# Gated cross-attention on eight cores: maxima spread by one fp32r product, and new orders of work on all queues

## The chip, the cores and the metric

The kernel runs on all 8 cores of one Trainium2 chip, one program for all, with other inputs on each. The metric is the device time of the slowest core in microseconds (us). Three runs before the change took 391.25, 392.49 and 392.76 us; the median is 392.49.

## The reference

A layer with two gated residual steps over x (4 batches, 256 tokens, 512 channels) and a context of 1601 rows of 512 channels per batch:

```python
q = (layernorm(x) @ Wq + bq)         # 32 heads of 128, 4 query heads per key head
k, v = split(ctx @ Wkv + bkv)        # 8 key heads of 128
o = softmax(q @ k.T / sqrt(128)) @ v # per head, over 1601 keys
x = x + tanh(g_xattn) * (o @ Wo + bo)
h = layernorm(x)                     # then a dense layer with a top-2 low-rank mixture
x = x + tanh(g_ffn) * (h @ W_base.T + b_base + mixture(h))
```

All of it is fp32. The attention's softmax subtracts the row's maximum first.

## The kernel before, in words

Each core has one batch and 128 of its tokens. Keys and values are projected anew on each core, key head by key head: a **group** g (0 to 7) is one key head with its 4 query heads, so a group's scores are 128 keys x 512 columns (4 heads x 128 tokens) per key tile, with 13 tiles (the last has 65 keys).

For precision each fp32 operand is split into two fp32r parts, hi (a copy) and lo (what the copy leaves), and a product is three matmuls, hi x lo, lo x hi, hi x hi (`product`, L1194 to L1202, whose matmuls are L1197, L1198 and L1199). ScalarE (ACT) makes most hi parts and copies scores out of PSUM (`evict`, L511); VectorE (DVE) makes most lo parts, the running maximum over score tiles (`running_max`, L828), subtracts the maximum (L840) and sums (L856); GpSimd (POOL) makes the lo parts of the probabilities (`p_lo`, L389) and, from group 1 on, splits the weights (L365, L368); SyncE (SP) issues every DMA.

The order of the work on each engine is written out by hand: every engine has its own list of steps per group, one list for even groups, one for odd ones, and one for the last two. The steps of group g (maximum, exponential, values, projection) lie between those of group g + 1 (keys, query, scores), so that TensorE (PE) has products while another engine works on what it needs next. Semaphores tie the lists together. An engine takes its list strictly in order, so a step that waits holds everything behind it.

The steps that matter here:

- `keys(g, c)`: keys of chunk c of the context (3 chunks of 384 rows, one of 449), 12 matmuls. `value_tile(pair, kt)`: values of key tile kt for two groups at once, 12 matmuls of 256 columns. `query(g)`: 12 matmuls of 512 columns. `scores(g, kt)` and `values(g, kt)`: 3 matmuls of 512 columns each. `scores` uses a ring of 3 PSUM banks and waits for the running maximum three tiles back; `p_hi` of tile kt uses a ring of 4 buffers and waits for `values` four tiles back.
- The row maximum: the running maximum has keys on partitions. `max_transposes` (L1296) turns it by four transposes (helper line L1246), `row_max` (L832) reduces along the free axis to one maximum per token and head, and `max_spread` (L1302) turns it back by four transposes of the broadcast maxima, so that each partition holds them in the free axis. `subtract_max` reads that bank.
- The start: SP issues the first key weights, the first value weights, four quarters of chunk 0, biases, x, two halves of chunk 1, the first query weights, and halves of chunks 2 and 3 (`load_ctx`, L297). `load_function_table` (L552) is ScalarE's first step; the table load stands behind its wait for a constant. PE starts with `keys(0, 0)`.
- `keep_warm(n)` (L1223) issues n transposes of the identity into a bank that nobody reads; the kernel has two of 16 near its end.

```python
def max_spread(g):
    pe.wait_ge(mr_s, g + 1)
    transposes([(bank(B_M)[:, h * TOK:(h + 1) * TOK], mrow[:, h:h + 1].to_broadcast([P, P]))
                for h in range(GQ)], mb_mm)
```

Of the kernel before, what the change touches and what calls it, by code (L numbers as in the profile page):

```python
# [49 lines left out]
CTX_PARTS = [DC] + [2] * (NCH - 1)  # L50
CTX_UNITS = [(c, i) for c in range(NCH) for i in range(CTX_PARTS[c])]
# [26 lines left out]
def build(nc, x, ctxT, g_xattn, g_ffn, Wq, biases_d, Wk, Wv, Wo, bo, WbT_d, b_base, RAT_d,  # L78
# [65 lines left out]
    mrow = sb("row_max", [P, GQ])  # L144
    csum = sb("column_sum", [P, QW])
# [36 lines left out]
    ctx_ld = [[sem(f"ctx_chunk{c}_part{i}_loaded") for i in range(CTX_PARTS[c])]  # L182
# [31 lines left out]
    mt_mm, mr_s, mb_mm = sem("max_transposed"), sem("row_max_ready"), sem("max_spread")  # L214
    sub_s, ex_s = sem("max_subtracted"), sem("exp_ready")
# [75 lines left out]
    def _(sp):  # L291

        def load_ctx(c, i):
            ks, (at, width, n) = ctx_part(c, i)[0], CHUNKS[c]
# [54 lines left out]
    def _(pool):  # L349
# [69 lines left out]
        for g in range(KVH - 2):  # L419
            if g % 2 == 0:  # L420
                split_wo(g, 0)
                for kt in range(0, 3):
                    p_lo(g, kt)
                split_wo(g, 1)
                for kt in range(3, 13):
                    p_lo(g, kt)
                split_wq(g + 2, 0)
                split_wk(g + 2)
                split_wq(g + 2, 1)
                split_wv(g // 2 + 1)  # L430
            else:
                for kt in range(0, 5):
                    p_lo(g, kt)
                split_wo(g, 0)
                for kt in range(5, 8):
                    p_lo(g, kt)
                split_wk(g + 2)
                split_wo(g, 1)
                for kt in range(8, 13):
                    p_lo(g, kt)  # L440
                for i in range(0, 2):
                    split_wq(g + 2, i)

        g = KVH - 2
        for kt in range(0, 2):
            p_lo(g, kt)
        split_wo(g, 0)
        for kt in range(2, 8):
            p_lo(g, kt)
        split_wo(g, 1)  # L450
        for kt in range(8, 13):
# [16 lines left out]
    def _(act):  # L468
        def ctx_hi(c, i):
            ks, n = ctx_part(c, i)[0], CHUNKS[c][2]  # L470
            act.wait_ge(ctx_ld[c][i], 16)
# [111 lines left out]
        for i in range(2, 4):  # L583
            ctx_hi(*CTX_UNITS[i])
        first_wv_hi(1)
        for i in range(4, 6):
            ctx_hi(*CTX_UNITS[i])
        v_hi(0, 0)
        k_hi(0, 0)
        x_hi()  # L590
        for i in range(0, 3):
            first_wq_hi(i)
        ctx_hi(*CTX_UNITS[6])
        first_wq_hi(3)
        ctx_hi(*CTX_UNITS[7])
        k_hi(0, 1)
        v_hi(0, 1)
        q_copy(0)
        ctx_hi(*CTX_UNITS[8])
        tanh_gates()  # L600
        q_hi(0)
        v_hi(0, 2)
        k_hi(0, 2)
        ctx_hi(*CTX_UNITS[9])
        for kt in range(0, 4):
            evict(0, kt)
        k_hi(0, 3)
        for kt in range(4, 12):
            evict(0, kt)
        v_hi(0, 3)  # L610
        evict(0, 12)

        for g in range(KVH - 2):
            if g % 2 == 0:
                k_hi(g + 1, 0)
                q_copy(g + 1)
# [4 lines left out]
                q_hi(g + 1)  # L621
# [983 lines left out]
```

## Time and profile before

| | us |
|---|---|
| median of three runs | 392.49 |
| the profiled execution, whole | 392.68 |
| its span on the slowest core (core 3), first to last instruction | 391.1 |
| spans of the eight cores | 388.0 to 391.1 |
| TensorE busy | 371.1 |
| GpSimd busy | 264.1 |
| VectorE busy | 284.6 |
| ScalarE busy | 229.8 |

The span is what the trace sees of one core; the time adds what lies around it. Busy time counts an engine's instructions, not its waits. Matmuls overlap, so their durations add up to more than their time: what one costs in a stream is read from the distance between starts. PE is the matmul, PEld the weight load beside it.

### The profile page before, as it was taken

What the parts mean: (1) busy time and instruction counts of PE and PEld (TensorE: products, weight loads), DVE (VectorE), ACT (ScalarE), POOL (GpSimd) and SP (SyncE); (2) the same over time, 40 slices, a digit from 0 to 9 for tenths busy, and PEclk for the clock granted to TensorE, in tenths of its full rate; (3) what the DMA queues carried; (4) which work ended last, traced back from release to release, by engine and by line L of the source; (5) the groups of instructions that cost most, each with busy time, mean ns of one, the idle gap of its engine ahead of it and who ended that gap; (6) DMA issues with size and microseconds to landing.
All of it is one profiled execution on the core that took longest, in us unless ns stands there. A gap on an engine that the chain in (4) does not pass through costs nothing.

```text
span 391.1 us, 7257 instructions; the slowest of 8 cores (388.0 to 391.1 us)
## 1 busy us (share of the span) xinstructions
PE 371.1 (95%) x2055; PEld 317.4 (81%) x2055; DVE 284.6 (73%) x433; ACT 229.8 (59%) x389; POOL 264.1 (68%) x203
## 2 busy tenths in 40 slices
PE   0899999999999999999999999999999999989986
PEld 0899698868988898978988888887988889858772
DVE  1676669866886459876887459876898379989852
ACT  2466547952876418853776519754676538868610
POOL 0204807787579937798489837799397938999901
PEclk9999999999999999999999999999999999999999
DMA  6953021023400051012300052012300030080000
GB/s 171 315 203 109 28 107 28 1 55 109 134 2 2 2 214 28 1 55 108 115 22 2 0 175 69 3 54 71 146 28 2 1 109 2 7 292 1 3 0 28
DMA packets 7207, 27.38 MB, mean 70 GB/s; under 512 B 1152, under 2 KB 2176, under 8 KB 4992
## 3 DMA queue, kind: packets, MB, share of 16 engines
q1 hardware_dynamic: 7168, 26.92, 20.7%
q8 instruction: 18, 0.29, 0.3%
q14 instruction: 21, 0.17, 0.1%
HBM read 26.65 MB, written 0.26 MB: 69 GB/s over the span
## 4 chain that ended last, share of the span: by engine, by line
PE 86%; DVE 4%; issue 3%; ACT 3%; DMA 2%; SPq 1%; POOL 0%; DVEq 0%; ACTq 0%; POOLq 0%
PE psum L1197 28%; PE psum L1198 26%; PE psum L1199 26%; PE psum L1246 4%; DMA x_in<-in_x 2%; DVE running_max L828 1%; PE psum L1529 1%; ACT pT_hi L550 1%; ACT scoresT L511 1%; ACT scoresT L534 1%; SPq L301 0%; POOL pT_lo L389 0%; PE psum L1524 0%; DVE v_lo L816 0%; DVE acc L889 0%
## 5 line engine op out<-in xcount | busy, mean ns | idle before, releaser
L389 POOL TENSOR_TENSOR pT_lo<-scoresT,pT_hi 128x512 fp32r<-128x512 f32 (+1 forms) x104 | 132.4, 1298 | 60.7 <-ACT pT_hi L550 60.6
L511 ACT ACTIVATE scoresT<-psum 128x512 f32<-128x512 f32 (+1 forms) x104 | 60.7, 596 | 33.7 <-PE psum L1199 23.7
L828 DVE TENSOR_TENSOR running_max<-psum,running_max 128x512 f32<-128x512 f32 (+1 forms) x88 | 60.4, 687 | 23.2 <-ACT scoresT L511 19.2
L550 ACT ACTIVATE pT_hi<-scoresT 128x512 fp32r<-128x512 f32 (+1 forms) x104 | 62.1, 625 | 10.2 <-PE psum L1199 8.6
L840 DVE TENSOR_TENSOR scoresT<-scoresT,psum 128x1024 f32<-128x1024 f32 (+1 forms) x64 | 62.0, 1011 | 6.7 <-PE psum L1246 6.7
L856 DVE TENSOR_TENSOR psum<-psum,scoresT 128x512 f32<-128x512 f32 x88 | 61.1, 694 | 5.0 <-DVE psum L856 0.5
L534 ACT ACTIVATE scoresT<-scoresT 128x1024 f32<-128x1024 f32 (+1 forms) x64 | 56.5, 895 | 9.6 <-DVE scoresT L840 9.3
L1197 PE MATMUL psum<-wv_hi,ctx_lo 128*128 128x256 f32 (+1 forms) x208 | 59.5, 286 | 0.5 <-DVE wv_lo L927 0.5
L1199 PE MATMUL psum<-wv_hi,ctx_hi 128*128 128x256 f32 (+1 forms) x208 | 58.8, 283 | 0.0
L1198 PE MATMUL psum<-wv_lo,ctx_hi 128*128 128x256 f32 (+1 forms) x208 | 58.8, 283 | 0.0
L1197 PE MATMUL psum<-ctx_hi,wk_lo 128*128 128x384 f32 (+1 forms) x128 | 46.9, 367 | 10.7 <-DVE ctx_lo L788 10.3
L1197 PE MATMUL psum<-q_hi,k_lo 128*128 128x512 f32 (+1 forms) x104 | 42.7, 410 | 2.8 <-DVE running_max L828 2.8
L1198 PE MATMUL psum<-ctx_lo,wk_hi 128*128 128x384 f32 (+1 forms) x128 | 45.0, 351 | 0.0
L1199 PE MATMUL psum<-ctx_hi,wk_hi 128*128 128x384 f32 (+1 forms) x128 | 44.7, 350 | 0.0
L1197 PE MATMUL psum<-pT_hi,v_lo 128*128 128x512 f32 (+1 forms) x104 | 42.0, 404 | 0.4 <-POOL pT_lo L389 0.3
L1197 PEld LDWEIGHTS psum<-wv_hi,ctx_lo 128*128 128x128 f32 (+1 forms) x208 | 39.0, 188 | 2.6 <-issue 1.0
L1198 PE MATMUL psum<-q_lo,k_hi 128*128 128x512 f32 (+1 forms) x104 | 41.0, 394 | 0.0
L481 ACT ACTIVATE k_hi<-psum,biases 128x384 fp32r<-128x384 f32 (+1 forms) x32 | 18.9, 590 | 37.6 <-PE psum L1199 37.5
L1199 PE MATMUL psum<-q_hi,k_hi 128*128 128x512 f32 (+1 forms) x104 | 41.0, 394 | 0.0
L1198 PE MATMUL psum<-pT_lo,v_hi 128*128 128x512 f32 (+1 forms) x104 | 41.0, 394 | 0.0
L1199 PE MATMUL psum<-pT_hi,v_hi 128*128 128x512 f32 (+1 forms) x104 | 40.8, 392 | 0.0
L1198 PEld LDWEIGHTS psum<-wv_lo,ctx_hi 128*128 128x128 f32 (+1 forms) x208 | 39.2, 188 | 1.6
(142 smaller groups left out, 709.1 us busy)
## 6 DMA issues: line engine op xcount, KB each, us to landing
wq_raw<-in_Wq SPq DMA_DIRECT2D x8, 1024.0 KB, 5.2
wo_raw<-in_Wo SPq DMA_DIRECT2D x7, 1024.0 KB, 5.2
wk_raw<-in_Wk SPq DMA_DIRECT2D x8, 256.0 KB, 2.6
wv_raw<-in_Wv SPq DMA_DIRECT2D x4, 512.0 KB, 3.6
ctx_raw<-in_ctxT SPq DMA_DIRECT2D x4, 384.0 KB, 10.6
last_wo_raw<-in_Wo SPq DMA_DIRECT2D x1, 1024.0 KB, 7.0
WbT<-in_WbT SPq DMA_DIRECT2D x1, 1024.0 KB, 9.2
ctx_raw<-in_ctxT SPq DMA_DIRECT2D x2, 449.0 KB, 13.1
```

Source lines behind the costliest of these rows:

```text
L389: pool.tensor_tensor(lo[0:n, :], sT[0:n, kt, :], f32(hi[0:n, :]), ALU.subtract)\
L481: act.activation(kh[0][:, valid], bank(k_bank(g, c), n), ACT.Identity, bias=bk[:, g:g + 1])\
L511: act.activation(sT[0:n, kt, :], bank(kt % S_RING)[0:n, :], ACT.Copy).then_inc(s_ev, 1)
L534: act.activation(part, part, ACT.Exp).then_inc(ex_s, 1)
L550: act.activation(p_slot(g, kt)[0][0:n, :], sT[0:n, kt, :], ACT.Copy).then_inc(p_hi_s, 1)
L828: dve.tensor_tensor(rmax[0:n, :], bank(kt % S_RING)[0:n, :], so_far, ALU.max).then_inc(mx_s, 1)
L840: dve.tensor_tensor(part, part, bank(B_M)[0:n, :].unsqueeze(1) .to_broadcast([n, len(STEPS[b]), QW]), ALU.subtract).then_inc(sub_s, 1)
L856: dve.tensor_tensor(sum_bank(g) if kt < KT - 1 else csum[:, :], sum_bank(g), sT[:, kt, :], ALU.add)\
L1197: nc.tensor.matmul(o, a[1], b[0], start=first, stop=False)
L1198: nc.tensor.matmul(o, a[0], b[1], start=False, stop=False)
L1199: ins = nc.tensor.matmul(o, a[0], b[0], start=False, stop=last)
L1246: ins = nc.tensor.transpose(o, source, ident[:, :])
```

## The change

Four things, on top of one another. The spread of the maxima becomes one fp32r matmul: VectorE multiplies the identity by the maxima (a diagonal per head, 128 x 512), and a matrix of ones times that gives each partition all maxima. The matrix of ones is made by ScalarE inside `load_function_table`, which moves from the front of ScalarE's list to a place behind `evict(0, 10)`. The context is loaded in two halves per chunk throughout, chunk 0 ahead of the value weights, and x behind the first half of chunk 1. PE gets 36 `keep_warm` transposes as soon as the identity is there. And the lists of all engines are written in another order, in the prologue, in even and odd groups, and in the last two.

The core of the diff (the reordered lists are cut to the places that the prediction speaks of):

```diff
+CTX_LOADS = 2
...
+    mdiag = sb("row_max_diagonal", [P, GQ, TOK], F32R)
+    ones = sb("ones", [P, P], F32R)
...
-            ks, (at, width, n) = ctx_part(c, i)[0], CHUNKS[c]
+            ks, (at, width, n) = slice(i * DC // CTX_LOADS, (i + 1) * DC // CTX_LOADS), CHUNKS[c]
...
         sp.dma_start(wk_raw[:, :, :], Wk[0]).then_inc(wk_ld, 16)
-        sp.dma_start(wv_raw[:, :, :], Wv[0]).then_inc(wv_ld, 16)
         for c in range(NCH):
-            for i in range(CTX_PARTS[c]):
+            for i in range(CTX_LOADS):
                 load_ctx(c, i)
+                if (c, i) == (1, 0):
+                    sp.dma_start(xin[:, :], x).then_inc(x_ld, 16)
             if c == 0:
+                sp.dma_start(wv_raw[:, :, :], Wv[0]).then_inc(wv_ld, 16)
                 sp.dma_start(biases[:, :], biases_d).then_inc(bias_ld, 16)
-                sp.dma_start(xin[:, :], x).then_inc(x_ld, 16)
...
             act.wait_ge(cst, 1)
+            act.activation(ones[:, :], half_neg[:, :].to_broadcast([P, P]), ACT.Copy, scale=-2.0).then_inc(ones_s, 1)
             act.activation(scrap[:, :], half_neg[:, :], ACT.Copy)
...
-        load_function_table()
         first_wk_hi()
+        for i in range(0, 4):
+            ctx_hi(*CTX_UNITS[i])
         for i in range(0, 2):
-            ctx_hi(*CTX_UNITS[i])
-        first_wv_hi(0)
...
+        for kt in range(4, 11):
             evict(0, kt)
+        load_function_table()
...
                .then_inc(mr_s, 1)
+            dve.wait_ge(mr_s, g + 1)
+            if g == 0:
+                dve.wait_ge(id_rdy, 2)
+            need(dve, mb_mm, g)
+            dve.tensor_tensor(mdiag[:, :, :], ident[:, :].unsqueeze(1).to_broadcast([P, GQ, TOK]),
+                              mrow[:, :].unsqueeze(2).to_broadcast([P, GQ, TOK]), ALU.mult).then_inc(md_s, 1)
...
         def max_spread(g):
-            pe.wait_ge(mr_s, g + 1)
-            transposes([(bank(B_M)[:, h * TOK:(h + 1) * TOK], mrow[:, h:h + 1].to_broadcast([P, P]))
-                        for h in range(GQ)], mb_mm)
+
+            pe.wait_ge(md_s, g + 1)
+            pe.wait_ge(ones_s, 1)
+            nc.tensor.matmul(bank(B_M), ones[:, :], mdiag[:, :, :].rearrange("p h t -> p (h t)"),
+                             start=True, stop=True).then_inc(mb_mm, 1)
...
+        pe.wait_ge(id_rdy, 2)
+        keep_warm(36)
+
         keys(0, 0)
-        for kt in range(0, 2):
+        for kt in range(0, 3):
             value_tile(0, kt)
         x_transposes()
-        for kt in range(2, 5):
+        keys(0, 1)
+        for kt in range(3, 6):
             value_tile(0, kt)
-        keys(0, 1)
         query(0)
-        value_tile(0, 5)
+        value_tile(0, 6)
         query_transposes(0)
```

In odd groups, POOL's list was five `p_lo`, a half of wo, three `p_lo`, wk, the other half of wo, five `p_lo`, wq; it is now

```python
split_wo(g, 0)
for kt in range(0, 3):
    p_lo(g, kt)
split_wk(g + 2)
for kt in range(3, 10):
    p_lo(g, kt)
split_wo(g, 1)
for kt in range(10, 13):
    p_lo(g, kt)
for i in range(0, 2):
    split_wq(g + 2, i)
```

and PE's list in odd groups, after maximum transposes, keys 0, spread, keys 1 and 2, query, keys 3 and query transposes, goes on with value tiles 0 and 1, scores 0 to 3, values 0 and 1, tile 2, values 2 to 4, tile 3, scores 4 and 5, values 5 and 6, scores 6, tiles 4 to 6, values 7 and the rest (before, values 0 and 1 came first, and tiles from scores 4 on). In even groups values 0 and 1 now come ahead of the first scores, and POOL splits the second half of wo behind its last `p_lo`. In the last two groups, PE's `row_sums` of group 6 move from behind the maximum transposes of group 7 to a place between scores 9 and 10, and VectorE's `accumulate` of group 6 moves ahead of the last `row_inverse`.

## Rows read from the trace of the kernel before

**Rows 1.** The page: the span, and each engine's busy time.

```profile
span 391.1 us, 7257 instructions; the slowest of 8 cores (388.0 to 391.1 us)
...
PE 371.1 (95%) x2055; PEld 317.4 (81%) x2055; DVE 284.6 (73%) x433; ACT 229.8 (59%) x389; POOL 264.1 (68%) x203
```

**Rows 2.** Windows: length, busy PE PEld DVE ACT POOL, clock, DMA share, GB/s.

```profile
10.00:20.00 10.00, 9.14 (x39) 8.69 (x40) 6.43 (x11) 3.89 (x8) 2.34 (x4) 1.00 0.97 317
...
95.00:140.00 45.00, 44.97 (x255) 39.09 (x254) 32.84 (x48) 27.14 (x46) 32.92 (x24) 1.00 0.14 44
140.00:185.00 45.00, 44.45 (x248) 38.27 (x247) 33.76 (x51) 26.92 (x46) 35.48 (x25) 1.00 0.24 82
...
340.00:350.00 10.00, 8.46 (x34) 5.16 (x33) 8.46 (x14) 8.48 (x16) 9.04 (x8) 1.00 0.78 262
```

**Rows 3.** Timeline (start, duration, instruction, [idle before <-releaser]): POOL and ScalarE, start.

```profile
1.38 1.28 ACT L554 ACT_TABLE_LOAD   x1 [1.38 <-POOL half_neg L351]
1.47 0.29 POOL L353 TENSOR_SCALAR_AFFINE_SELECT ident<-ident 128x128 f32<-128x128 f32 x1 [0.17 <-POOL ident L350]
...
4.46 0.63 ACT L558 ACTIVATE wk_hi<-wk_raw 128x512 fp32r<-128x512 f32 x1 [1.58 <-DMA wk_raw<-in_Wk]
...
8.76 0.52 ACT L472 ACTIVATE ctx_hi<-ctx_raw 128x384 fp32r<-128x384 f32 x1 [3.68 <-DMA ctx_raw<-in_ctxT]
...
29.47 0.60 ACT L487 ACTIVATE q_nat<-psum 128x512 f32<-128x512 f32 x1 [1.68 <-PE psum L1199]
```

**Rows 4.** Timeline: TensorE's first products.

```profile
10.31 0.66 PE L1197 MATMUL psum<-ctx_hi,wk_lo 128*128 128x384 f32 x1 [10.31 <-DVE ctx_lo L788]
...
13.97 0.52 PE L1199 MATMUL psum<-ctx_hi,wk_hi 128*128 128x384 f32 x1
...
15.04 0.55 PE L1197 MATMUL psum<-wv_hi,ctx_lo 128*128 128x256 f32 x1 [0.55 <-DVE wv_lo L927]
...
18.97 0.28 PE L1197 MATMUL psum<-wv_hi,ctx_lo 128*128 128x256 f32 x1
...
19.09 0.28 PE L1198 MATMUL psum<-wv_lo,ctx_hi 128*128 128x256 f32 x1
```

**Rows 5.** Timeline: VectorE on x.

```profile
13.01 0.69 DVE L932 BATCH_NORM_STATS2 stats<-x_in 128x6 f32<-128x512 f32 x1 [0.57 <-DMA x_in<-in_x]
...
15.83 0.75 DVE L944 TENSOR_SCALAR xn<-x_in,mean_var,rstd_scaled 128x512 f32<-128x512 f32 x1 [0.34 <-POOL rstd_scaled L376]
```

**Rows 6.** Timeline: TensorE near the end, after the last projection.

```profile
378.41 1.91 PE L1226 MATMUL psum<-ident 128*128 128x128 f32 x16
...
381.98 1.17 PE L1524 MATMUL psum<-RAT,f_xT 128*128 128x136 f32 x8 [0.41 <-ACT f_xT L774]
```

**Rows 7.** Timeline: row maximum and spread of group 3.

```profile
181.46 0.42 PE L1197 MATMUL psum<-ctx_hi,wk_lo 128*128 128x384 f32 x1
...
182.00 0.68 DVE L832 TENSOR_REDUCE row_max<-psum 128x4 f32<-128x512 f32 x1
...
183.65 0.60 PE L1246 MATMUL psum<-ident,row_max 128*128 128x128 f32 x4
...
184.35 0.69 DVE L840 TENSOR_TENSOR scoresT<-scoresT,psum 128x512 f32<-128x512 f32 x1 [1.68 <-PE psum L1246]
```

**Rows 8.** Timeline: the spread of group 7, and POOL's first low halves after it.

```profile
351.52 0.60 PE L1246 MATMUL psum<-ident,row_max 128*128 128x128 f32 x4
...
355.04 2.56 POOL L389 TENSOR_TENSOR pT_lo<-scoresT,pT_hi 128x512 fp32r<-128x512 f32 x2
```

**Rows 9.** Timeline: end of group 1, POOL's last split and TensorE's next query.

```profile
134.35 1.04 POOL L365 TENSOR_SCALAR wq_hi<-wq_raw 128x1024 fp32r<-128x1024 f32 x1
135.54 2.41 POOL L368 TENSOR_TENSOR wq_lo<-wq_raw,wq_hi 128x1024 fp32r<-128x1024 f32 x1
...
138.25 0.39 PE L1197 MATMUL psum<-wq_hi,xT_lo 128*128 128x512 f32 x1
...
141.00 0.38 PE L1246 MATMUL psum<-ident,running_max 128*128 128x128 f32 x2
```

More of the change, by code:

```diff
@@ L444, in _ @@
         g = KVH - 2
-        for kt in range(0, 2):
[L446 to L451, printed above, removed]
+        for i in range(0, 2):
+            split_wo(g, i)
+        for kt in range(0, 13):
             p_lo(g, kt)
@@ L959, in _ @@
             ctx_lo(*CTX_UNITS[i])
+        for i in range(0, 2):
+            first_wv_lo(i)
         x_stats()
@@ L1138, in _ @@
             normalise_last(i)
-        last_o_lo(0)
-        accumulate(g)
-        last_o_lo(1)
+        for i in range(0, 2):
+            last_o_lo(i)
         gated_base_bias()
@@ L1377, in _ @@
         keys(0, 3)
-        for kt in range(4, 11):
-            scores(0, kt)
-        value_tile(0, 7)
-        for kt in range(11, 13):
+        for kt in range(4, 13):
             scores(0, kt)
@@ L1428, in _ @@
                 max_spread(g)
+                for c in range(1, 3):
+                    keys(g + 1, c)
                 query(g + 1)
-                keys(g + 1, 1)
+                keys(g + 1, 3)
                 query_transposes(g + 1)
-                for c in range(2, 4):
-                    keys(g + 1, c)
+                for kt in range(0, 2):
+                    value_tile((g + 1) // 2, kt)
+                for kt in range(0, 4):
+                    scores(g + 1, kt)
                 for kt in range(0, 2):
@@ L1435, in _ @@
                     values(g, kt)
-                for kt in range(0, 2):
-                    scores(g + 1, kt)
+                value_tile((g + 1) // 2, 2)
                 for kt in range(2, 5):
                     values(g, kt)
-                for kt in range(2, 5):
+                value_tile((g + 1) // 2, 3)
+                for kt in range(4, 6):
                     scores(g + 1, kt)
-                for kt in range(0, 3):
+                for kt in range(5, 7):
+                    values(g, kt)
@@ L1443, in _ @@
+                scores(g + 1, 6)
+                for kt in range(4, 7):
                     value_tile((g + 1) // 2, kt)
-                scores(g + 1, 5)
-                value_tile((g + 1) // 2, 3)
-                scores(g + 1, 6)
-                for kt in range(5, 8):
+                values(g, 7)
+                scores(g + 1, 7)
+                for kt in range(8, 10):
                     values(g, kt)
-                scores(g + 1, 7)
-                value_tile((g + 1) // 2, 4)
+                row_sums(g)
@@ L1451, in _ @@
+                values(g, 10)
                 scores(g + 1, 8)
[L1452 to L1456 removed]
+                inverse_spread(g)
+                for kt in range(11, 13):
                     values(g, kt)
[L1458 to L1460 removed]
+                value_tile((g + 1) // 2, 7)
@@ L1461, in _ @@
+                for kt in range(9, 11):
+                    scores(g + 1, kt)
+                project(g, 0)
                 for kt in range(11, 13):
                     scores(g + 1, kt)
-                value_tile((g + 1) // 2, 7)
-                for h in range(0, 4):
+                for h in range(1, 4):
                     project(g, h)
@@ L1475, in _ @@
             keys(g + 1, c)
-        value_tile((g + 1) // 2, 8)
-        for kt in range(0, 2):
+        for kt in range(8, 10):
+            value_tile((g + 1) // 2, kt)
+        for kt in range(0, 3):
             scores(g + 1, kt)
-        value_tile((g + 1) // 2, 9)
-        scores(g + 1, 2)
         value_tile((g + 1) // 2, 10)
@@ L1484, in _ @@
             value_tile((g + 1) // 2, kt)
-        for kt in range(4, 13):
+        for kt in range(4, 10):
+            scores(g + 1, kt)
+        row_sums(g)
+        for kt in range(10, 13):
             scores(g + 1, kt)
@@ L1489, in _ @@
         max_transposes(g + 1)
-        row_sums(g)
         values(g, 2)
         max_spread(g + 1)
-        values(g, 3)
+        for kt in range(3, 9):
+            values(g, kt)
         inverse_spread(g)
-        for kt in range(4, 13):
+        for kt in range(9, 13):
             values(g, kt)
```

442 lines of the change are left out of this document (215 added, 227 removed).

## The prediction

> **What bounds the kernel now.** I read the page first: TensorE is busy for 371.1 of 391.1 us and no other engine for more than 73% [rows 1]. The profiled execution took 392.68 us, 1.6 beyond its span and 0.2 above the median of the three runs (392.49). Then the windows by stage and the start's timelines, to see where the 20 us without a product lie: 10.3 of them before the first product [rows 4], 0.03 to 0.55 in each 45 us of the group loop and 1.5 in 340 to 350 [rows 2]. So the loop is bound by products, and what is to be had lies at the start and near the end. (A measurement of this kernel tells about 0.5%, 2 us, from no change.)
>
> The timelines of the start say why. ScalarE starts to split the first key weights at 4.46 and then waits for the first quarter of the context until 8.76, since the value weights travel ahead of it [rows 3]. The first product starts at 10.31. It and its followers are slow: the twelfth key product, of 384 columns like all of them, starts 3.66 later, so they lie 0.33 apart (384 columns at 1.2 GHz take 0.32) [rows 4], where twelve later fit in 2.19 us, 0.18 each [rows 7]. Value products of 256 columns are 0.12 apart from 18.97 on [rows 4], so the level of 2.4 GHz came after some 8.5 us of products with one pause (the last key product starts at 13.97, the first value product at 15.04). The window's clock column reads 1.00 throughout and does not show this; the starts do. The slow level costs 12 x 0.14 = 1.7 for the keys and, for the 18 products from 15.04 to 18.97, 3.9 - 18 x 0.12 = 1.8; the pause costs 0.75. So the start holds 10.3 + 4.2 us.
>
> **The prologue, step by step.** PE gets 36 transposes of the identity before any data. The same ones at the end take 0.11 us each (sixteen in 1.91) [rows 6]. At the low level I take twice that. They start when the identity is ready, near 1.9 (POOL begins its last step at 1.47 and takes 0.29 [rows 3]). If they raise the level, and half of them run at each, they end at 1.9 + 18 x 0.22 + 18 x 0.11 = 7.8; if not, at 9.7.
>
> Landings: 704 KB (value weights, first quarter) took from 4.4 to 8.7, 164 KB a us. The window from 10 to 20 moves 317 [rows 2]. With the context's two halves (384 KB each) first, then the value weights (512), biases, a half of chunk 1, x, and the other half, these two rates put half 0 at 5.7 to 6.7, half 1 at 6.9 to 9.1, value weights at 8.6 to 12.2. I take 6.2, 8.0, 10.4. Now x has 384 KB more ahead of it; it was read at 13.01 [rows 5], and comes at 12.6 to 14.2; I take 13.4. SP issues two transfers fewer, and all well ahead of these landings.
>
> ScalarE: the table load (1.28 us) stood in the idle time before the weights [rows 3]; its first activation is now the split of wk, which waits for the DMA, so the load follows that wait: 4.44 to 5.72, wk split by 6.35, context parts at 6.9, 7.4, 8.6, 9.1. Its price is half a microsecond on the first part, covered by half 1. VectorE follows 0.6 behind each. So keys begin at 7.75, their fourth part at 9.8, and they end near 10.4 at full clock. The value weights, split at 11.1 and 11.7, give the first low half at 11.8: tiles 0 to 2 (twelve products of 0.12 each, 1.4 a tile) run from 11.9 to 16.1. x took 3.6 us from 13.01 to the end of its normalising at 16.6 [rows 5], so it is ready at 17.0, and PE waits a microsecond there. Then four transposes (0.44), keys of chunk 1 (2.1), three tiles (4.2), query (2.75): 26.7. Before, the copy of that query started at 29.47 [rows 3], with one tile less done (1.4). The gain is 30.9 - 26.7, less 0.2 for the copy's start behind its products: **4.0**. Fast landings and an early x give 5.3; x at 14.2 gives 3.2.
>
> **The spread.** Each group loses four transposes (4 x 0.11 = 0.44) for one product of 512 columns (0.23, twelve in 2.75 [rows 9]): 0.21 a group. VectorE gains a 128x512 product of identity and maxima; I price it as the 128x512 subtraction, 0.69 [rows 7]. It stands between row maximum and spread. In group 3 the maximum ends at 182.68 and the spread starts at 183.65, behind twelve key products: 0.1 + 0.69 + 0.1 end at 183.57, 0.08 before. Groups 0 to 6 repeat this, with 0.02 to 0.26 left, and VectorE idles there (1.68 in group 3). If that cover is gone, PE stops for what is missing. Seven groups give 1.4; I take **1.2**, between 1.4 and nothing.
>
> In the last group the cover is short: one value product follows the transposes, and the spread started at 351.52 [rows 8]; now row maximum and diagonal need 1.6 from the transposes' end against 0.7 of values, so PE stands 0.9, less 0.44 for the row-sum transposes, which move ahead into a wait on the running maximum. The exponentials come 0.7 later, but POOL's first low half of that group started only when POOL came free at 355.04 [rows 8], and now comes at 355.2 to 355.7. I charge **0.4**, between 0 and 0.9.
>
> **The loop's other orders** (ACT, DVE, POOL, PE) I cost at 0: the same instructions stand in the same loop, and PE's products hide them while each operand is ready. The bounds are a gain of 2.0 (0.5 from a 45 us window and the 1.5 of 340 to 350 [rows 2]) and the loss of the slower rival below. The ones (one activation) and the later copy stand between evictions of group 0, 0.5 us behind which a query of 2.75 still runs; the accumulate moved before the last row inverse falls into its wait. Both 0.
>
> **Sum:** 392.7 - 4.0 - 1.2 + 0.4 = 387.9 against the profiled execution; 0.2 less against the median, **387.8** rounded up, as another core may then be slowest (they spread from 388.0 to 391.1 [rows 1]).
>
> **Rivals.**
> *The transposes do not raise the clock* (0.22). For it: nothing in the trace shows transposes alone raising it. Against: at the end PE does only transposes and pauses from 378.41 to 381.98, and the eight products then starting take 1.17 us, of 136 columns twice, 0.11 each at 2.4 GHz and 0.23 at 1.2, which would make some 1.9 [rows 6]; but that shows holding, not raising. Here: keys at 9.7, twelve at 0.32 to 13.6; if the level rises 8.5 us after 9.7, 1.8 tiles run at 2.56 each and the rest at 1.4, to 19.9; transposes, keys, tiles and query end at 29.4. Gain 1.3: **390.4**. The Trainium skill, "TensorE: Matmul & The Clock Gate", Part 4 (PE-mode transpose), says that transposes don't engage the full clock in the way matmuls do; by that rule this case comes, and the warm-up only occupies PE.
>
> *Slower: POOL overruns in odd groups* (0.12). Before, POOL split the next wq until 137.95 and the query started at 138.25 [rows 9]: 0.3 left. Now values 0 stand behind four scores, 18.2 us after the group's first transposes (keys 8.8, query 2.75, two tiles 2.8, scores 2.8, transposes and spread 1.1), and low half 4 needs the slot that values 0 free, at 18.9. Behind it POOL has nine low halves of 1.28, a wo half and two wq halves of 3.6: 41.2, with waits for values 7 behind three tiles 42.8. The next query comes at 45.7: 2.9 left. That is the point: if the slot waits add over 2.9, the query waits, and in three odd groups. With 5.3 more it is 3 x 2.4 = 7.2: **395.0**. For it: the ring of four slots. Against: wo's first split now fills POOL's idle start.
>
> *The loop improves too* (0.16): landings fast (1.3) and 2.0 of the loop's and tail's idle gone: **384.5**.
>
> **How the numbers follow.** Forecast 0.50, by itself 385.8 to 389.8. Faster: nearly all of it and of the third, half of the first rival, 0.76; within 0.5%: 0.15; slower 0.09, most of the second. The range, 384.0 to 391.8, leaves out the second rival and the ends of the others.
>
> **What would show it.** Right: the first key product near 7.8 with starts 0.18 apart; one wait near 10.4 to 11.9 and one for x; the first maxima's transposes some 4 us before 51.5; one 512-column product per spread, not waited for in groups 0 to 6, and a wait of 0.9 in group 7. Wrong: key products 0.32 apart; wq splits ending at the query's start; PE idle over 0.6 us in a 45 us window of the loop.

## The result, and the profile after

The changed kernel takes **395.32 us** (median of seven runs) against 392.49: ratio 1.0081, 95% interval [1.0064, 1.0097]. It is slower, by 0.8%; the forecast was 387.8. Ratios and intervals, here and below, leave out executions in which the cores of one die show a lower granted clock than the others (one of these seven, 411.03), so that a ratio can differ a little from that of the two medians. The profiled execution took 395.22 us, with a span of 393.7 on its slowest core (core 3, as before).

The first and third line of the page, after (before: [rows 1]):

```profile
span 393.7 us, 7313 instructions; the slowest of 8 cores (390.3 to 393.7 us)
...
PE 374.6 (95%) x2067; PEld 318.9 (81%) x2067; DVE 295.8 (75%) x441; ACT 231.3 (59%) x390; POOL 265.7 (67%) x203
```

VectorE is busy 11.2 us longer. Eight diagonals at the forecast's 0.69 would be 5.5; they are 8.4 (four of 0.69 and four of 1.27 to 1.54), and the context's low parts have grown by 2.2.

To see where the time went, take two marks on TensorE's timeline: the start of the transposes of the maxima in group 0 and in group 7. Before, they start at 51.50 and 349.92 and TensorE ends at 387.75; after, at 50.08, 349.49 and 390.28. So the prologue and group 0's scores gain 1.42, the seven groups between lose 0.99, and the stretch behind group 7's maxima loses 2.96. The sum is +2.53. The forecast had -4.0, -1.2 and +0.4 for the three.

**The prologue worked as forecast, up to the query.** Windows of one microsecond, TensorE alone: length, its busy time with the instructions that start, clock, DMA share, GB/s.

```profile
2.00:3.00 1.00, 1.00 (x5) 1.00 0.83 197
...
4.00:5.00 1.00, 1.00 (x7) 1.00 1.25 323
5.00:6.00 1.00, 1.00 (x10) 1.00 0.67 98
6.00:7.00 1.00, 1.00 (x11) 1.00 1.07 226
```

TensorE runs nothing but warm-up transposes here. Five to seven of them start in a microsecond, then ten and eleven: they raised the level from 1.2 to 2.4 GHz by themselves, near 5.1 us, and the clock column does not show it. The Trainium skill, "TensorE: Matmul & The Clock Gate", Part 4 (PE-mode transpose), says that transposes don't engage the full clock; for these fp32 transposes the trace says otherwise.

Timelines of TensorE and of ScalarE at the start (before: [rows 3, 4]):

```profile
7.80 0.42 PE L1200 MATMUL psum<-ctx_hi,wk_lo 128*128 128x384 f32 x1 [0.17 <-issue]
...
9.75 0.41 PE L1200 MATMUL psum<-ctx_hi,wk_lo 128*128 128x384 f32 x1 [0.65 <-DVE ctx_lo L784]
...
11.75 0.36 PE L1200 MATMUL psum<-wv_hi,ctx_lo 128*128 128x256 f32 x1 [0.71 <-DVE wv_lo L929]
...
17.29 0.63 PE L1249 MATMUL psum<-ident,xn 128*128 128x128 f32 x4 [1.06 <-DVE xn L946]
...
27.13 0.60 ACT L490 ACTIVATE q_nat<-psum 128x512 f32<-128x512 f32 x1 [2.17 <-PE psum L1202]
```

The first key product starts at 7.80 (forecast 7.75), there are three waits, and the query's copy starts at 27.13 with one value tile more behind it: 29.47 - 27.13 + 1.4 = 3.7 gained. Of that 1.9 is gone again when the last keys of group 0 end. Timelines of VectorE and GpSimd, after:

```profile
32.86 5.08 DVE L784 TENSOR_TENSOR ctx_lo<-ctx_raw,ctx_hi 128x898 fp32r<-128x898 f32 x2
...
32.73 1.05 POOL L370 TENSOR_SCALAR wq_hi<-wq_raw 128x1024 fp32r<-128x1024 f32 x1 [15.98 <-DMA wq_raw<-in_Wq]
33.93 3.05 POOL L373 TENSOR_TENSOR wq_lo<-wq_raw,wq_hi 128x1024 fp32r<-128x1024 f32 x1
36.96 1.89 POOL L370 TENSOR_SCALAR wq_hi<-wq_raw 128x1024 fp32r<-128x1024 f32 x1
```

and the same work in the kernel before:

```profile
33.54 1.08 DVE L788 TENSOR_TENSOR ctx_lo<-ctx_raw,ctx_hi 128x898 fp32r<-128x898 f32 x1
34.96 1.84 DVE L788 TENSOR_TENSOR ctx_lo<-ctx_raw,ctx_hi 128x898 fp32r<-128x898 f32 x1 [0.34 <-ACT ctx_hi L472]
...
34.82 1.05 POOL L365 TENSOR_SCALAR wq_hi<-wq_raw 128x1024 fp32r<-128x1024 f32 x1 [18.52 <-DMA wq_raw<-in_Wq]
```

The context's last two low parts took 1.08 (GpSimd idle) and 1.84 (begun during a split). Now both meet GpSimd's splits and take 5.08 together; GpSimd's own instructions stretch too (3.05 for 2.40, 1.89 for 1.05). TensorE needs 3.93 us for the keys that wait for them, from 35.46, where it needed 2.45.

**The diagonal is short only where GpSimd is idle.** Timelines of VectorE, GpSimd and TensorE in groups 0 and 1, after (before, group 3: [rows 7]):

```profile
51.65 0.69 DVE L834 TENSOR_TENSOR row_max_diagonal<-ident,row_max 128x512 fp32r<-128x512 f32 x1 [0.17 <-DVE row_max L828]
...
91.70 1.29 DVE L834 TENSOR_TENSOR row_max_diagonal<-ident,row_max 128x512 fp32r<-128x512 f32 x1 [0.17 <-DVE row_max L828]
...
91.41 1.05 POOL L370 TENSOR_SCALAR wv_hi<-wv_raw 128x1024 fp32r<-128x1024 f32 x1
...
92.40 0.33 PE L1202 MATMUL psum<-ctx_hi,wk_hi 128*128 128x384 f32 x1
93.25 0.47 PE L1309 MATMUL psum<-row_max_diagonal,ones 128*128 128x512 f32 x1 [0.52 <-DVE row_max_diagonal L834]
```

In even groups GpSimd stands idle beside it, it takes 0.69 to 0.70, and the spread isn't waited for. In groups 1, 3 and 5, while GpSimd splits the next value weights, it takes 1.29, 1.48 and 1.27, and the spread starts 0.85 to 1.1 behind the product ahead of it, where 0.17 was usual: 2.4 us in the three.

**The last group.** Timelines of the same engines, then the window behind them with all engines (clock: third number from the end):

```profile
351.08 1.54 DVE L834 TENSOR_TENSOR row_max_diagonal<-ident,row_max 128x512 fp32r<-128x512 f32 x1 [0.17 <-DVE row_max L828]
...
351.05 1.04 POOL L370 TENSOR_SCALAR last_wo_hi<-last_wo_raw 128x1024 fp32r<-128x1024 f32 x1
...
356.13 3.83 POOL L394 TENSOR_TENSOR pT_lo<-scoresT,pT_hi 128x512 fp32r<-128x512 f32 x3 [1.26 <-ACT pT_hi L553]
...
350.42 0.40 PE L1202 MATMUL psum<-pT_hi,v_hi 128*128 128x512 f32 x1
352.88 0.47 PE L1309 MATMUL psum<-row_max_diagonal,ones 128*128 128x512 f32 x1 [2.07 <-DVE row_max_diagonal L834]
...
353.48 0.63 PE L1201 MATMUL psum<-pT_lo,v_hi 128*128 128x512 f32 x1
353.91 0.63 PE L1202 MATMUL psum<-pT_hi,v_hi 128*128 128x512 f32 x1
```

```profile
353.00:357.00 4.00, 4.00 (x11) 3.15 (x12) 3.90 (x7) 2.76 (x5) 2.74 (x2) 0.57 0.00 2
```

TensorE waits 2.07 (forecast 0.9). Then its products lie 0.43 apart in place of 0.23: the granted clock was half, 1.2 GHz, for 3.4 us. And GpSimd's first low half comes at 356.13, 1.26 after GpSimd was free, where before it began the moment GpSimd came free, at 355.04 [rows 8].

The half clock does not follow every such wait. Core 4 in the same execution (one of its products, then the same window):

```profile
352.37 0.47 PE L1309 MATMUL psum<-row_max_diagonal,ones 128*128 128x512 f32 x1 [2.06 <-DVE row_max_diagonal L834]
```

```profile
353.00:357.00 4.00, 4.00 (x20) 3.18 (x19) 4.00 (x5) 3.23 (x5) 2.75 (x3) 1.00 0.01 2
```

It waits as long, 2.06, and its clock stays at 2.4 GHz; core 0 is the same. On these two TensorE ends 39.85 and 39.86 after the start of group 7's maxima, on core 3 40.79. So 0.93 of the 2.96 lost there is the half clock, and the rest, some 2.0, is the longer chain.

### The profile page after: what moved, and what is told of

The parts are those of the page before. It is cut to its first block, busy times and chain, and to the rows that moved or that the text cites. A ratio compares the mean times of both kernels' runs of the same rounds, so it can differ in the third digit from the quotient of the medians.

```text
span 393.7 us, 7313 instructions; the slowest of 8 cores (390.3 to 393.7 us)
## 1 busy us (share of the span) xinstructions
PE 374.6 (95%) x2067; PEld 318.9 (81%) x2067; DVE 295.8 (75%) x441; ACT 231.3 (59%) x390; POOL 265.7 (67%) x203
## 4 chain that ended last, share of the span: by engine, by line
PE 73%; DVE 11%; issue 5%; DMA 4%; ACT 3%; POOL 1%; SPq 1%; DVEq 0%; ACTq 0%; POOLq 0%
PE psum L1200 23%; PE psum L1202 22%; PE psum L1201 22%; PE psum L1249 3%; DMA x_in<-in_x 2%; DMA wk_raw<-in_Wk 1%; DVE row_max_diagonal L834 1%; DVE scoresT L842 1%; DVE running_max L824 1%; DVE ctx_lo L784 1%; ACT scoresT L514 1%; PE psum L1543 1%; ACT pT_hi L553 1%; DVE psum L858 1%; PE psum L1309 1%
## 5 line engine op out<-in xcount | busy, mean ns | idle before, releaser
L842 DVE TENSOR_TENSOR scoresT<-scoresT,psum 128x1024 f32<-128x1024 f32 (+1 forms) x64 | 62.8, 1013 | 5.9 <-PE psum L1309 5.9
L1200 PE MATMUL psum<-wv_hi,ctx_lo 128*128 128x256 f32 (+1 forms) x208 | 58.6, 282 | 0.7 <-DVE wv_lo L929 0.7
L1201 PE MATMUL psum<-wv_lo,ctx_hi 128*128 128x256 f32 (+1 forms) x208 | 58.0, 279 | 0.0
L1200 PE MATMUL psum<-ctx_hi,wk_lo 128*128 128x384 f32 (+1 forms) x128 | 45.5, 355 | 2.1 <-DVE ctx_lo L784 1.9
L1201 PE MATMUL psum<-ctx_lo,wk_hi 128*128 128x384 f32 (+1 forms) x128 | 44.2, 345 | 0.0
L1200 PE MATMUL psum<-pT_hi,v_lo 128*128 128x512 f32 (+1 forms) x104 | 43.0, 414 | 0.3 <-POOL pT_lo L394 0.3
L1200 PEld LDWEIGHTS psum<-wv_hi,ctx_lo 128*128 128x128 f32 (+1 forms) x208 | 38.2, 184 | 2.4 <-issue 1.2
L1201 PEld LDWEIGHTS psum<-wv_lo,ctx_hi 128*128 128x128 f32 (+1 forms) x208 | 38.3, 184 | 1.4
L1202 PEld LDWEIGHTS psum<-wv_hi,ctx_hi 128*128 128x128 f32 (+1 forms) x208 | 38.2, 184 | 0.0
```

What stands on the lines that cost most here:

```text
L842: dve.tensor_tensor(part, part, bank(B_M)[0:n, :].unsqueeze(1) .to_broadcast([n, len(STEPS[b]), QW]), ALU.subtract).then_inc(sub_s, 1)
L1200: nc.tensor.matmul(o, a[1], b[0], start=first, stop=False)
L1201: nc.tensor.matmul(o, a[0], b[1], start=False, stop=False)
L1202: ins = nc.tensor.matmul(o, a[0], b[0], start=False, stop=last)
```

## The experiments

**Theory.** A VectorE instruction with both inputs in SBUF and a GpSimd instruction that reads SBUF hold each other up. The diagonal and the context's low parts are such instructions. **Rivals:** the new orders cost the time, not the spread; any VectorE work is slowed beside GpSimd; in the last group TensorE's wait and its clock are what costs.

Four experiments (e5 to e8) were timed on another chip, where the kernel before took 404.63 us and the profiles show stretches of 15.1 us at a granted clock of 0.81; they are compared with the kernel before on that chip, and read for their traces. On the chips of the others it took 391.9 to 392.3.

### One half of the change alone

e1 is the kernel before with the new loads, warm-up and prologue; e2 the kernel before with the new spread; e3 the changed kernel with the spread of before.

```diff
 e3 (e2 puts into the kernel before what e3 takes out)
-            pe.wait_ge(md_s, g + 1)
-            pe.wait_ge(ones_s, 1)
-            nc.tensor.matmul(bank(B_M), ones[:, :], mdiag[:, :, :].rearrange("p h t -> p (h t)"),
...
+            pe.wait_ge(mr_s, g + 1)
+            transposes([(bank(B_M)[:, h * TOK:(h + 1) * TOK], mrow[:, h:h + 1].to_broadcast([P, P]))
...
```

> The kernel before with the change's prologue alone (loads, warm-up, prologue orders; spread and loop lists as before). Theory (VectorE instructions with both inputs in SBUF stretch while POOL splits weights): the two low halves of context chunk 3 still meet POOL's first wq split and take some 2.5 us each, so only 1.0 to 1.5 us of the prologue's gain of 3.7 are left: 391.0 to 391.5. If the prologue's gain were complete: 388.5.

> The kernel before with the new spread alone. Theory (the diagonal stretches from 0.69 to 1.3 to 1.5 us in odd groups and in group 7, where POOL is splitting weights): TensorE waits at the spread 0.6 to 0.9 in groups 1, 3, 5 and over 1 in group 7; 393.5 to 395.0. Rival 1 (only the chain is longer by 0.7, the diagonal is 0.69 everywhere): waits only in group 7, 392.0 to 393.0. Rival 2 (the loss lies in the new orders of the loop): 391.0 to 391.5, the sum of eight spreads at 0.2 saved.

> The changed kernel with the four transposes of the maxima back, all new orders kept. Theory: the waits at the spread of groups 1, 3, 5 (0.7 to 0.9) and of group 7 (2.2, and 1.6 at half clock behind it) go, eight spreads cost 0.2 more: 390.5 to 392.0. Rival 2 (the orders): 395 to 397.

Measured on one chip (before: 392.01): e1 391.40, ratio 0.9981 [0.9966, 0.9997]; e2 402.81, 1.0255 [1.0229, 1.0282]; e3 390.69, 0.9959 [0.9943, 0.9976]. So the loss is the new spread's. The loop's orders gain 0.7 in time (391.40 to 390.69, the intervals overlap) and show more in the traces: from group 0's maxima to group 7's every core of e1 needs 298.5, the cores of e3 297.2 to 297.9, about 1.0 less. e2 missed its 393.5 to 395.0 by 8 us, but by the expected mechanism, as its traces show; VectorE, GpSimd and TensorE in its group 1:

```profile
93.18 2.75 DVE L842 TENSOR_TENSOR row_max_diagonal<-ident,row_max 128x512 fp32r<-128x512 f32 x1 [0.17 <-DVE row_max L836]
...
93.01 2.37 POOL L371 TENSOR_TENSOR wv_lo<-wv_raw,wv_hi 128x1024 fp32r<-128x1024 f32 x1
...
93.88 0.33 PE L1209 MATMUL psum<-ctx_hi,wk_hi 128*128 128x384 f32 x1
96.18 0.47 PE L1316 MATMUL psum<-row_max_diagonal,ones 128*128 128x512 f32 x1 [1.97 <-DVE row_max_diagonal L842]
```

There the diagonal starts 0.17 behind GpSimd's long step (2.37) in place of its short one (1.05), and ends 0.55 after that step does: 93.01 + 2.37 + 0.55 = 95.93. In the changed kernel the same sum is 91.41 + 1.05 + 0.53 = 92.99. It stands for the whole of the GpSimd instruction that it finds under way, and then does its work. Each core of e2 has three waits of about 2 us, in groups 1, 3 and 5; the half clock comes at two of them on its slowest core and at one on each of the others.

### Another engine, another form, another place

e4 makes the diagonal on ScalarE, four activations; e6 on VectorE with the maximum as a scalar operand; e7 leaves the row maximum in PSUM; e8 keeps GpSimd quiet while the diagonal is made.

```diff
 e4
+            for h in range(GQ):
+                ins = act.activation(mdiag[:, h, :], ident[:, :], ACT.Copy, scale=mrow[:, h:h + 1])
 e6
-            dve.tensor_tensor(mdiag[:, :, :], ident[:, :].unsqueeze(1).to_broadcast([P, GQ, TOK]),
...
+            for h in range(GQ):
+                ins = dve.tensor_scalar(mdiag[:, h, :], ident[:, :], mrow[:, h:h + 1], None, ALU.mult)
 e7
-            dve.tensor_reduce(mrow[:, :], bank(B_M).rearrange("p (h n) -> p h n", h=GQ), AX.X, ALU.max)\
+            dve.tensor_reduce(bank(B_M, GQ), bank(B_M).rearrange("p (h n) -> p h n", h=GQ), AX.X, ALU.max)\
...
-                              mrow[:, :].unsqueeze(2).to_broadcast([P, GQ, TOK]), ALU.mult)
+                              bank(B_M, GQ).unsqueeze(2).to_broadcast([P, GQ, TOK]), ALU.mult)
 e8
+                pool.wait_ge(md_s, g + 2)
                 split_wv(g // 2 + 1)
...
+        for kt in range(0, 4):
+            p_lo(g + 1, kt)
+        split_wo(g + 1, 1)
```

> The changed kernel with the diagonal made by ScalarE, four activations of 128x128 (some 0.2 to 0.3 each) with the maximum as scale. Theory: ScalarE does not stretch beside POOL, the four take about 1.0 in every group alike, waits at the spread are 0.3 or less in groups 0 to 6 and about 1.3 in group 7 without a fall of the clock: 391.0 to 392.5. Rival 1 (the longer chain alone): a chain of 1.0 in place of 0.69 to 1.5 leaves the time at 394.5 to 396.

> The changed kernel; the diagonal is made by four VectorE instructions of 128x128, each the identity times one maximum per partition as its scalar operand, so that only one tensor is read from SBUF. If two SBUF tensors are the condition: four times some 0.2 us, 0.75 to 0.85 in all, in every group alike, TensorE's waits at the spread below 0.35 in groups 1, 3 and 5 and near 1.5 in group 7; 391.5 to 393.0. If any VectorE read of SBUF, or a VectorE instruction with one input that takes both of its read ports, is held up beside GpSimd: the diagonal again above 1.2 in odd groups only, 395 to 397.

> The changed kernel; the row maximum is written to the first four columns of its own PSUM bank, so that the diagonal reads the identity from SBUF and the maxima from PSUM, otherwise the same instruction. Theory (two inputs in SBUF): 0.69 to 0.75 in all groups, also beside GpSimd's splits; waits at the spread below 0.25 in groups 1, 3 and 5, about 1.4 in group 7, perhaps without the fall of the granted clock; 391.0 to 392.5. Rival (any VectorE work is slowed beside those splits): 1.3 to 1.5 as in the changed kernel, 395 to 396.

> The changed kernel, its diagonal untouched; GpSimd waits until the diagonal of the odd group is made before it splits the next value weights, and splits the second half of the last output weights behind the first four low halves of group 7. Theory (GpSimd's splits beside it stretch the diagonal): 0.69 to 0.72 in groups 1, 3, 5 and 7, waits at the spread below 0.25 in 1, 3 and 5 and about 1.4 in 7; 391.0 to 392.8. Rival (something else in odd groups, such as VectorE's own order): 1.3 again, 395 to 396.

**e4** missed: 396.28, ratio 1.0095 [1.0066, 1.0125]. ScalarE's diagonal takes the same in all groups, group 1 for one:

```profile
91.12 1.28 ACT L588 ACTIVATE row_max_diagonal<-ident,row_max 128x128 fp32r<-128x128 f32 x4 [2.90 <-DVE row_max L841]
```

ScalarE isn't held up beside GpSimd, but 1.28 is over TensorE's cover in every group: the spread starts 0.5 to 0.7 late in groups 0 to 6 and 1.9 in group 7, with the half clock behind it on four of the eight cores.

**e6** is the worst of all, 421.97 against 404.63, 1.0434 [1.0400, 1.0467]; VectorE and GpSimd in group 1:

```profile
95.22 4.63 DVE L835 TENSOR_SCALAR row_max_diagonal<-ident,row_max 128x128 fp32r<-128x128 f32 x4 [0.17 <-DVE row_max L828]
...
95.22 1.04 POOL L370 TENSOR_SCALAR wv_hi<-wv_raw 128x1024 fp32r<-128x1024 f32 x1
96.42 2.34 POOL L373 TENSOR_TENSOR wv_lo<-wv_raw,wv_hi 128x1024 fp32r<-128x1024 f32 x1
98.72 1.04 POOL L370 TENSOR_SCALAR wo_hi<-wo_raw 128x1024 fp32r<-128x1024 f32 x1
```

In even groups the four took 0.87. Here they last until 99.85. One by one they took 1.13, 0.27, 2.38 and 1.09, and the first, third and fourth of them each end 0.08 or 0.09 behind the end of one GpSimd instruction (96.26, 98.76, 99.76): three of the four short ones each lost a turn. So "two inputs in SBUF" isn't the only condition; this form, with one, is blocked too.

**e7**, group 1, VectorE and GpSimd; the same instruction, in a split as before:

```profile
93.80 0.69 DVE L833 TENSOR_TENSOR row_max_diagonal<-ident,psum 128x512 fp32r<-128x512 f32 x1 [0.17 <-DVE psum L827]
...
93.33 1.04 POOL L369 TENSOR_SCALAR wv_hi<-wv_raw 128x1024 fp32r<-128x1024 f32 x1
```

0.69 to 0.70 in all eight groups, and the spread of groups 1, 3 and 5 starts 0.24, 0.34 and 0.44 behind the product ahead: theory. The time, 404.43 against 404.63, has no interval; the changed kernel wasn't timed on that chip. In group 7 the spread still starts 1.4 late, and the half clock follows on one of the eight cores, the slowest.

**e8** shows the same from the other side: the diagonal takes 0.69 in all groups, and the spread of groups 1, 3 and 5 starts 0.25 late at most. Its time, 407.59, ratio 1.0084 [1.0030, 1.0138], missed: the split of the last output weights, moved behind four low halves, held the fifth back, TensorE waited 2.85 us for it until 373.83, and 6.8 us at half clock came with it. That is a fault of the experiment's other edit.

The Trainium skill, "SBUF — State Buffer", Who interferes with whom, has the rule: a VectorE instruction with two SBUF inputs contends with a GpSimd instruction that reads SBUF, whichever starts first keeps the shared ports for all of its length and the other blocks, and a tensor with a scalar can run in a mode that takes both ports. The traces agree: the sums under e2, e6's turns, and e7's 0.69. The context's two low parts, shown under the result, agree from both sides: they and GpSimd's instructions end in turn, at 33.78, 34.72, 36.98, 37.94 and 38.85, each a little less than its own undisturbed length behind the other's end. In which mode e6's instructions ran, no row shows.

### The context's last parts

e5 is the changed kernel, and e11 the kernel e3, with GpSimd's first split behind the context.

```diff
         clear_score_tail()
+        pool.wait_ge(c_split, len(CTX_UNITS))
         for i in range(0, 2):
             split_wq(1, i)
```

> The changed kernel; GpSimd waits with its first split of query weights until VectorE has made the last low part of the context. Theory (a VectorE instruction with both inputs in SBUF and a GpSimd instruction that reads SBUF hold each other up): the two low parts of 128x898 take 1.1 to 1.2 us each (512 columns take 0.69, so 898 some 1.15) where they took 5.1 together, the wait ahead of the last keys of group 0 (1.4 us at 36.5) falls below 0.4, the first transposes of the maxima start near 49.0 in place of 50.08, and the whole takes about 1 us less than the changed kernel: 393.9 to 394.7. Rival (that wait has another cause, the landing of the context or ScalarE): low parts short, the wait still above 1, 395 to 396.

> The changed kernel with the four transposes of the kernel before in place of the diagonal and its product, and GpSimd's first split of query weights waiting for the last low part of the context. Theory (what the new prologue gained is given back between 27 and 40 us, 1.9 us of it, of which 1.5 ahead of the last keys of group 0 to VectorE's two low parts standing beside GpSimd's splits): these low parts 1.1 to 1.2 each, the wait ahead of those keys below 0.4 in place of 1.1, first maxima near 49.2, and 1 to 1.5 us less than the same kernel without the wait, whose ratio was 0.9959: 0.991 to 0.994. Rival (the gain is lost again in the loop whatever its cause): 0.995 to 0.997.

e5: 407.67 against 404.63, 1.0071 [1.0022, 1.0120], too wide to tell from the changed kernel's ratio. e11: **389.65** against 392.29, 0.9934 [0.9916, 0.9953], beside e3's 0.9959 [0.9943, 0.9976], as expected, though the intervals overlap. VectorE and GpSimd in e11:

```profile
33.13 2.09 DVE L781 TENSOR_TENSOR ctx_lo<-ctx_raw,ctx_hi 128x898 fp32r<-128x898 f32 x2
...
35.43 1.06 POOL L367 TENSOR_SCALAR wq_hi<-wq_raw 128x1024 fp32r<-128x1024 f32 x1 [18.40 <-DVE ctx_lo L781]
```

Both parts in 2.09 in place of 5.08, in e5 too; the keys take 2.45 again, and the first maxima start at 48.45: 3.05 earlier than before the change. GpSimd's first split starts 2.7 later, and TensorE's next query doesn't wait for it.

### The last group

e9 is the changed kernel once more; e10 gives its spread in group 7 three more value tiles as cover; e12 has all three remedies (maxima in PSUM, two tiles of cover, GpSimd's wait); e13 is the changed kernel with transposes in group 7 alone; e14 has e12's diagonal in groups 0 to 6, transposes in group 7, and the wait.

```diff
 e10
-        values(g, 2)
+        for kt in range(2, 6):
+            values(g, kt)
         max_spread(g + 1)
...
 e13
+            if g == KVH - 1:
+                pe.wait_ge(mr_s, g + 1)
+                transposes([(bank(B_M)[:, h * TOK:(h + 1) * TOK], mrow[:, h:h + 1].to_broadcast([P, P]))
+                            for h in range(GQ)], mb_mm)
+                return
```

> The changed kernel as it is, once more, so that the runs beside it can be set against it on the same chip: ratio to the kernel before 1.006 to 1.010, diagonals of 0.7 in even and 1.3 to 1.6 us in odd groups.

> The changed kernel with three more value tiles of group 6 between the transposes and the spread of group 7 (2.1 us more of products as cover), all else untouched. Theory (the wait of 2.2 us in group 7 and the fall of the granted clock that follows it cost 3 to 4 us of the 7 by which the forecast missed): diagonal still 1.5, the wait 0.1 to 0.4, no record of clock 0.5 near 353, ratio to before 0.998 to 1.001. Rival (the fall comes anyway at that place, or the later start of the exponentials is what costs): a fall remains, or the subtractions start no earlier and the last group's end stays within 1 us; ratio 1.004 to 1.009.

> The changed kernel with all three remedies at once: the row maximum left in PSUM, so that the diagonal has one input in SBUF; two more value tiles of group 6 as cover of the spread of group 7; GpSimd's first split waiting for the last low part of the context. Theory: diagonals 0.69 in all groups, no wait at a spread over 0.5, no fall of the clock in group 7, and the eight single products then save about 1.2 to 1.6 over the transposes: ratio to before 0.988 to 0.992, below that of the kernel with the transposes back and the same wait. Rival (one product is worth no more than the transposes once the stalls are gone): the two within 0.002 of each other.

> The changed kernel with the four transposes of the kernel before in group 7 alone, its diagonal left out there; groups 0 to 6 untouched. Theory (in the last group the diagonal lies on the chain maximum, subtraction, exponential, low half that sets the end, whether TensorE has cover or not): from the transposes of its maxima to TensorE's last instruction 37.9 us, as with transposes throughout, in place of 40.8, so about 2.9 less than the changed kernel: ratio to before 0.999 to 1.003, below the 1.006 of the kernel with more cover. Rival (what costs there is TensorE's wait and its clock, which the cover took away): 1.004 to 1.007.

> The diagonal with the maxima left in PSUM in groups 0 to 6, the transposes of the kernel before in group 7, and GpSimd's first split waiting for the last low part of the context. Theory: seven products at 0.28 in place of 0.44 save 1.1, longer waits in groups 1, 3 and 5 take back some 0.5, and the last group runs as with transposes: 0.5 to 0.8 less than the kernel with transposes throughout and the same wait (ratio 0.9934), so 0.990 to 0.993. Rival (the single product brings nothing even when nothing is held up): 0.9930 to 0.996.

From the timelines: when group 7's transposes of the maxima start, and how long after that GpSimd's first low half starts and TensorE ends (us; slowest core of each profile).

| kernel | us, ratio to before | group 7's maxima | low half after | TensorE's end after |
|---|---|---|---|---|
| before | 392.49 | 349.92 | 5.12 | 37.83 |
| changed | 395.32, 1.0081 | 349.49 | 6.64 | 40.79 |
| e10 cover | 394.79, 1.0060 [1.0044, 1.0077] | 348.73 | 6.66 | 39.88 |
| e12 all three | 390.91, 0.9960 [0.9945, 0.9975] | 346.98 | 5.79 | 39.01 |
| e13 transposes there | 392.75, 1.0015 [1.0000, 1.0030] | 349.63 | 5.11 | 38.19 |
| e14 PSUM, transposes there | 389.99, 0.9953 [0.9940, 0.9966] | 346.86 | 5.12 | 38.19 |
| e11 transposes throughout | 389.65, 0.9934 [0.9916, 0.9953] | 346.58 | 5.12 | 37.91 |

e9 repeats the change: 395.81, 1.0085 [1.0066, 1.0104]. e10 was expected at 0.998 to 1.001 and missed. TensorE and GpSimd in its group 7:

```profile
351.75 0.40 PE L1202 MATMUL psum<-pT_hi,v_hi 128*128 128x512 f32 x1
352.14 0.47 PE L1309 MATMUL psum<-row_max_diagonal,ones 128*128 128x512 f32 x1
...
355.39 2.56 POOL L394 TENSOR_TENSOR pT_lo<-scoresT,pT_hi 128x512 fp32r<-128x512 f32 x2 [1.23 <-ACT pT_hi L553]
```

The spread starts 0.39 behind the product ahead of it (0.23 is usual), and in group 7 no core shows the half clock, but GpSimd still stands 1.23 for the high half, and TensorE's end comes only 0.9 nearer: the 39.88 of the changed kernel's two cores without the half clock. Behind group 7's maxima no other group's products are left to fill in for long; the chain maximum, diagonal, spread, subtraction, exponential, low half sets the end, and cover on TensorE doesn't shorten it. e13 does (392.75, as expected): 2.6 of the 2.96 lost there come back. So the rival for the last group falls, but for its 0.9. e12's 39.01 parts the rest: with a diagonal of 0.69, cover and no half clock, 1.2 are still lost against 37.83 (e7, without the cover, ends at the same 39.0 on its seven cores without the half clock), and the stretch from 0.69 to 1.54 is worth the 0.9 between 39.01 and 39.88.

e12 and e14 answer what one product is worth where it isn't held up. e14, TensorE in group 1, start to start:

```profile
90.68 0.33 PE L1205 MATMUL psum<-ctx_hi,wk_hi 128*128 128x384 f32 x1
90.94 0.47 PE L1317 MATMUL psum<-row_max_diagonal,ones 128*128 128x512 f32 x1
91.25 0.34 PE L1203 MATMUL psum<-ctx_hi,wk_lo 128*128 128x384 f32 x1
```

It occupies 0.28 to 0.31, the transposes 0.44: about 0.15 a group. In odd groups it starts 0.1 to 0.25 late even so, 0.5 in the three. From group 0's maxima to group 7's e14 needs 298.50, e12 298.10 and e11, with transposes, 298.13; the medians of their eight cores are 297.31, 297.39 and 297.43. The expected half microsecond isn't there, and both e12 (0.988 to 0.992) and e14 (0.990 to 0.993) missed. Whether the diagonal's 0.69 on VectorE takes it back is open; at any rate the change of method is worth less than can be told here.

### The warm-up

e15 is e11 without it.

```diff
-        keep_warm(36)
```

> The kernel with transposes throughout and GpSimd's first split waiting (ratio 0.9934), without the 36 warm-up transposes. Theory (they raise the granted level before the first key product, and that is part of what the prologue gained): key products 0.32 to 0.34 apart, the level rising some microseconds into the first values, the first maxima 1 to 2.5 later, ratio 0.996 to 1.000. Rival (TensorE waits for the context's parts there in any case, and the level would have risen soon enough): at most 0.5 later, 0.992 to 0.9945.

390.89 against 391.87, 0.9975 [0.9965, 0.9985]. TensorE:

```profile
8.54 0.66 PE L1191 MATMUL psum<-ctx_hi,wk_lo 128*128 128x384 f32 x1 [8.54 <-DVE ctx_lo L781]
...
9.32 0.52 PE L1193 MATMUL psum<-ctx_hi,wk_hi 128*128 128x384 f32 x1
9.64 0.52 PE L1191 MATMUL psum<-ctx_hi,wk_lo 128*128 128x384 f32 x1
...
14.85 0.28 PE L1193 MATMUL psum<-wv_hi,ctx_hi 128*128 128x256 f32 x1
14.96 0.28 PE L1191 MATMUL psum<-wv_hi,ctx_lo 128*128 128x256 f32 x1
```

The keys run 0.32 apart, and full speed comes at some 14.9. Yet the first maxima start at 48.97, only 0.5 after e11's, and the medians of the eight cores are the same (48.2): with the warm-up TensorE waits there for the context, the value weights and x, and slow products fill those waits. By the ratios (0.9975 and 0.9934, against two sets of runs of the kernel before) it is 1.6. The time is not all in the spans: it exceeds the longest core's by 1.5 to 3.0 in e15's runs, by 1.5 or 1.6 in those of every other experiment, and the longest span itself is 388.6 in the median, against 388.0 in e11. The ratio falls where the theory put it, the delay where the rival did: the warm-up is worth 0.5 us at most up to the first maxima, the runs show 1.2 to 1.6 in the whole, and what the part outside the spans comes from is open.

## Why the prediction was wrong

Three terms missed, the prologue's by 2.6, the spread's by 2.2 and group 7's by 2.6: 7.3 of the 7.5 us between 387.8 and 395.32. The collision of VectorE with GpSimd has a part in all three; in group 7 the longer chain and the half clock come on top.

**The prologue's step held, its cover did not.** Warm-up, landings, first product and the query's copy came as worked out: 3.7 of the forecast 4.0. The prediction counted them to the query and carried them to the end, and that step failed: 1.42 were left at group 0's maxima. Between the query and there 2.3 were lost, 1.5 of it at the last keys and 0.4 at the scores behind them, both gone in e11, which keeps 3.05: VectorE's queue, moved forward, met GpSimd's first split.

**The spread, the failed step: "I price it as the 128x512 subtraction, 0.69".** This is the term whose working broke. The size holds only beside an idle GpSimd. The subtraction reads PSUM and SBUF, the diagonal SBUF twice; the nearest row was the context's low part (1.08 and 1.84), not the subtraction. With 0.02 to 0.26 of cover left, 0.6 to 0.8 more is a wait each time, and the prediction itself said that TensorE then stops: -1.2 became +0.99 up to group 7, and would have been some 2 without the 1.0 that the orders gained. Even at 0.69 the spread came 0.1 to 0.25 late in odd groups. The product, too, takes 0.28 to 0.31, not 0.23.

**Group 7: 0.4 charged, 2.96 lost.** The diagonal was 1.54 there, the wait 2.07, the half clock behind it (0.93) unforeseen. The chain was mis-sized too: the prediction let GpSimd's late start hide most of the delay, with a first low half at 355.2 to 355.7, 5.3 to 5.8 after group 7's maxima. It came after 6.64, and in e12 with the predicted 0.69 after 5.79, where 1.2 were still lost.

**The loop's orders at 0** gained some 1.0 between the marks (e1 against e3), within the bound of 2.0. **Rivals:** the transposes did raise the clock; GpSimd didn't overrun, the last split of group 1 ends at 136.39 and its query starts at 137.46, with no wait; the third's time didn't come, though its gain in the loop did. The slower result came from a mechanism that was no rival; that the second rival's 395.0 lies beside the measured 395.32 is luck. Set against e11 by the two marks, on the slowest cores: 1.63 up to group 0's maxima, 1.26 in the seven groups, 2.89 behind them, in all 5.8; measured 395.32 or 395.81 less 389.65, 5.7 to 6.2.

## What to carry to other kernels

Before pricing a new VectorE instruction by a row, match where its inputs lie, and look at what GpSimd runs at each place where it will stand: the same instruction was 0.69 or 2.75 us. In these runs an operand left in PSUM kept it clear of GpSimd, and a split that could wait cost nothing to move. Where the last group drains, count the chain and not TensorE's cover, and follow a prologue's gain past the next engine that it makes collide.

## What was not expected of the hardware

Four VectorE instructions of 128x128 with a scalar operand took 0.87 us alone and 4.63 beside GpSimd's splits. Transposes alone raised TensorE to 2.4 GHz. At the wait of 2.0 to 2.1 in group 7 the granted clock fell to half, for 3.4 or 6.8 us, on six cores of the changed kernel's profiled execution and on four of e9's; at 1.2 to 1.3 in e7 on one of eight. Eight products then lie 0.43 apart in place of 0.23, 1.6 us, of which 0.93 reached the end. In e10 and e13, where the spread starts 0.4 and 0.6 behind the product ahead of it, it fell on none.
